# Eight fp32 products in place of 24 rounded ones for the first weight of a graph network

## The edit

W0's halves are no longer made: `high_of_w0`, `low(0, ...)` and the split of t for layer 0 go. ScalarE copies the turned t into `t32` in fp32, and the support is eight fp32 products of `t32` by the landed `raw`, row block 0 first. Eight chunks of counts, not twelve, precede the first of them. Four low halves of `wdst_r` (chunks 8 to 11) move from ScalarE to VectorE, some of ScalarE's chunks change their order, and the load of W2 waits for the support instead of the low halves of W0.

```diff
-LOW_BY_ACT = [0, 1, 2, 3, 8, 9, 10, 11, 12, 13]
+LOW_BY_ACT = [0, 1, 2, 3, 12, 13]
...
             for s in range(1, NW):
-                if s >= RAW:
-                    sp.wait_ge(wlo_made, PIECE * (s - RAW + 1))
+                if s == RAW:
+                    sp.wait_ge(sup_done, NH)
+                elif s > RAW:
+                    sp.wait_ge(wlo_made, PIECE * (s - RAW))
...
-            high_of_w0(0)
             for i in range(2):
                 act.wait_ge(turned, NH)
-                nc.scalar.activation(t_hi[:, 2 * i:2 * i + 2], t_ps[i][:].rearrange("p (c n) -> p c n", c=2),
-                                     ACT.Copy).then_inc(thi_made, 1)
-            high_of_w0(1)
+                nc.scalar.activation(t32[:, 2 * i:2 * i + 2], t_ps[i][:].rearrange("p (c n) -> p c n", c=2),
+                                     ACT.Copy).then_inc(t0_made, 1)
...
-            t_low(0)
             add_bias(0)
...
-            t_low(1)
-            low(0, 0)
-            low(0, 1)
+            wdst_low(4, 4)
             dve.wait_ge(rs_made, 1)
             dve.wait_ge(dn_made, 1)
             nc.vector.tensor_tensor(sup_scale[:], dn[:], rs[:, 0], ALU.mult).then_inc(sscale_made, 1)
-            wdst_low(4, 4)
+            wdst_low(8, 4)
...
-            count(12, 12)
+            count(12, 8)
...
-            pe.wait_ge(thi_made, 2)
-            pe.wait_ge(whi_made, PIECE)
-            times_weight(sup_ps, 0, 0, [(0, 0)], True, False)
-            count(24, 8).then_inc(counted, 1)
-            times_weight(sup_ps, 0, 1, [(0, 0)], True, False)
+            def support(h, c):
+                pe.wait_ge(t0_made, c // PC + 1)
+                pe.wait_ge((in_w0_first, in_w[0])[c // PC], 16)
+                return nc.tensor.matmul(sup_ps[h][:], t32[:, c, h * P:(h + 1) * P], raw[:, 0, c],
+                                        start=c == 0, stop=c == DC - 1)
+
+            support(0, 0)
+            count(20, 12).then_inc(counted, 1)
+            support(0, 1)
...
-            pe.wait_ge(tlo_made, 2)
-            for h in range(NH):
-                times_weight(sup_ps, 0, h, [(1, 0)], False, False)
-            for h in range(NH):
-                for c in range(DC):
-                    pe.wait_ge(wlo_made, c // PC + 1)
-                    mm = nc.tensor.matmul(sup_ps[h][:], t_hi[:, c, h * P:(h + 1) * P], w_lo[0][:, c],
-                                          start=False, stop=c == DC - 1)
-                mm.then_inc(sup_done, 1)
+            for h, c in ((0, 2), (0, 3), (1, 0), (1, 1), (1, 2), (1, 3)):
+                mm = support(h, c)
+                if c == DC - 1:
+                    mm.then_inc(sup_done, 1)
```

More of the change, by code:

```diff
@@ L52 @@
 CAST_W = (1,)
-ROUNDED_W = [s for s in range(NW) if s not in CAST_W]
+ROUNDED_W = [s for s in range(1, NW) if s not in CAST_W]
 B_SCALE = {k: 0.5 if k == 1 else 1.0 for k in range(1, K)}
@@ L177, in build @@
         whi_made, wlo_made = sem("whi_made"), sem("wlo_made")
-        turned, thi_made, tlo_made = sem("turned"), sem("thi_made"), sem("tlo_made")
+        turned, t0_made = sem("turned"), sem("t0_made")
         counted, adj_made, deg_done, deg_copied, dn_made, sscale_made = (sem(n) for n in (
@@ L272, in _ @@
         def _(act):
[L273 to L277, removed]
             def high(s):
@@ L333, in _ @@
                                      scale=sup_scale[:, h:h + 1]).then_inc(suphi_made, 1)
[L334 to L337, removed]
+            wdst(0, range(8, 12))
             act.wait_ge(mean1_made, 1)
@@ L346, in _ @@
                                      accum_out=x1_sq[:, h:h + 1]).then_inc(sq1_made, 1)
-            wdst(1, range(10, 11))
-            for c in (11, 12, 13):
+            for c in (12, 13):
+                wdst(0, range(c, c + 1))
                 wdst(1, range(c, c + 1))
-                wdst(0, range(c, c + 1))
+            wdst(0, range(14, 16))
             act.wait_ge(in_cols, 16)
@@ L364, in b_copy @@
                     nc.scalar.activation(b32[k][:, h], z_ps[k][h][:], ACT.Copy).then_inc(b32_made, 1)
-            wdst(0, range(14, 18))
+            wdst(0, range(16, 18))
             high(2)
@@ L440, in low @@
                                         w_hi[slot][:, part].bitcast(F32), ALU.subtract).then_inc(wlo_made, 1)
[L442 to L445, removed]
             def add_bias(h):
@@ L689, in low_wait @@
             def low_wait(s):
-                pe.wait_ge(wlo_made, PIECE * (s + 1))
+                pe.wait_ge(wlo_made, PIECE * s)
             def times_weight(ps, s, h, terms, first, last):
@@ L762, in _ @@
             weighted(0, 12)
-            pe.wait_ge(tlo_made, 2)
+            pe.wait_ge(t0_made, 2)
             for h in range(NH):
```

## The program it belongs to

```python
# layer 0
h = relu(layernorm(x))
support = h @ W0                                  # 256x512 by 512x512
adj = zeros(n, n).at[src, dst].set(1.0) + eye(n)
d = rsqrt(adj.sum(axis=1, keepdims=True))
x = x + (d * adj * d.T) @ support + bias
# layer 1: Chebyshev polynomials of degree 0 to 4
xn = layernorm(relu(layernorm(x))) * gamma + beta
prop(h) = segment_sum(norm_w[:, None] * h[src], dst)
T0, T1, Tk = xn, prop(xn), 2 * prop(T(k-1)) - T(k-2)
out = sum over k of Tk @ cheb_W[k].T + cheb_b
x = x + xn @ lin_W.T + lin_b + leaky_relu(out)
```

## The kernel as it stood

| what | value |
|---|---|
| median of 3 runs | 86.99 us |
| profiled execution, its time | 86.93 us |
| its span | 85.1 us |
| TensorE busy | 81.4 us (96%), 398 products |
| VectorE, ScalarE busy | 65.3 us, 48.2 us |
| granted TensorE clock | 9 tenths or more in all 40 slices |
| L827 (fp32, 128x256) in the trace | 2 records of 377 ns |
| products with w_hi or w_lo, L702 | 52, 52 and 44 records, mean 393 to 398 ns |

### One profiled run, no edit

The page is one execution under the profiler, slowest core; times in us unless marked ns, Lnnn a source line. Parts: engine busy times, 40 slices in busy tenths (PEclk is TensorE's granted clock), DMA queues, the critical chain, the costliest instruction groups (busy, mean ns, idle before and its releaser), DMA issues.

```text
span 85.1 us, 1181 instructions
## 1 busy us (share of the span) xinstructions
PE 81.4 (96%) x398; PEld 65.5 (77%) x398; DVE 65.3 (77%) x112; ACT 48.2 (57%) x92; POOL 9.7 (11%) x20
## 2 busy tenths in 40 slices
PE   5999999999999999999999999999999999999970
PEld 3779877874887776888888888888888888888960
DVE  3799998997995899999898053690487499796670
ACT  6097899678799799899900190650454220220400
POOL 6100613540026202000000030000000000000000
PEclk9999999999999999999999999999999999999999
DMA  0785379999999943799402750003920000000033
GB/s 15 257 269 221 81 185 389 400 402 384 375 404 413 402 154 108 233 398 322 178 0 23 264 206 0 0 0 43 368 82 8 0 0 0 0 0 0 0 123 123
DMA packets 6805, 14.54 MB, mean 171 GB/s; under 512 B 784, under 2 KB 1040, under 8 KB 6800
## 3 DMA queue, kind: packets, MB, share of 16 engines
q1 hardware_dynamic: 5152, 9.23, 34.2%
q0 software_dynamic: 1648, 5.24, 18.0%
HBM read 9.75 MB, written 0.52 MB: 121 GB/s over the span
## 4 chain that ended last, share of the span: by engine, by line
PE 88%; DVE 7%; issue 1%; DVEq 0%
PE bank L702 36%; PE bank L743 15%; PE bank L818 13%; PE bank L654 10%; PE bank L806 3%; PE bank L666 3%; PE bank L757 3%; DVE w_lo L439 3%; PE bank L727 2%; PE bank L672 2%; DVE t_hi L523 1%; DVE t L523 1%; DVE t_lo L533 1%; DVE wdst_r L426 1%; PE bank L718 1%
## 5 line engine op out<-in xcount | busy, mean ns | idle before, releaser
L439 DVE TENSOR_TENSOR w_lo<-raw,w_hi 128x1024 fp32r<-128x1024 f32 x14 | 16.4, 1219 | 0.0
L743 PE MATMUL bank<-wdst_r,src_r 128*128 128x512 f32 x64 | 15.3, 392 | 0.0
L301 ACT ACTIVATE wdst_r<-onehot,ew_hi 128x256 fp32r<-128x256 bf16 x32 | 13.9, 500 | 0.0
L743 PEld LDWEIGHTS bank<-wdst_r,src_r 128*128 128x128 f32 x64 | 11.9, 188 | 2.5
L702 PE MATMUL bank<-w_hi,t_hi 128*128 128x512 f32 x52 | 13.5, 397 | 0.0
L702 PE MATMUL bank<-w_hi,t_lo 128*128 128x512 f32 x52 | 13.1, 393 | 0.0
L702 PE MATMUL bank<-w_lo,t_hi 128*128 128x512 f32 x44 | 11.4, 398 | 0.1
L702 PEld LDWEIGHTS bank<-w_hi,t_lo 128*128 128x128 f32 x52 | 9.7, 188 | 2.1
L702 PEld LDWEIGHTS bank<-w_hi,t_hi 128*128 128x128 f32 x52 | 9.5, 188 | 2.2 <-issue 0.3
L293 ACT ACTIVATE w_hi<-raw 128x1024 fp32r<-128x1024 f32 x10 | 10.0, 1054 | 0.9 <-DMA raw<-wt 0.9
L702 PEld LDWEIGHTS bank<-w_lo,t_hi 128*128 128x128 f32 x44 | 8.2, 188 | 2.2 <-DVE w_lo L439 0.5
(11 more groups left out here) (110 smaller groups left out, 107.8 us busy)
## 6 DMA issues: line engine op xcount, KB each, us to landing
raw<-wt SPq DMA_DIRECT2D x6, 1024.0 KB, 5.7
src_r<-onehot POOLq DMA_DIRECT2D x2, 1024.0 KB, 10.5
src_r<-onehot POOLq DMA_DIRECT2D x4, 512.0 KB, 4.4
raw<-w SPq DMA_DIRECT2D x2, 512.0 KB, 5.3
w_hi<-wt POOLq DMA_DIRECT2D x1, 1024.0 KB, 8.8
x_sb<-x SPq DMA_DIRECT2D x2, 256.0 KB, 3.1
row_bias<-rows SPq DMA_DIRECT2D x1, 512.0 KB, 10.0
row_bias<-rows SPq DMA_DIRECT2D x1, 256.0 KB, 2.6
```

The source lines that it names most:

```text
L301: nc.scalar.activation(wdst_r[:, c, part], onehot[:, c // QUAD, 1, c % QUAD], ACT.Copy, scale=scale[:, c:c + 1]).then_inc(made, 1)
L439: nc.vector.tensor_tensor(w_lo[slot][:, part], raw[:, s % RAW, part], w_hi[slot][:, part].bitcast(F32), ALU.subtract).then_inc(wlo_made, 1)
L743: mm = nc.tensor.matmul(aw_ps[m][:], src_r[:, c % SRC_RING, m * P:(m + 1) * P], wdst_r[:, c].rearrange("p t n -> p (t n)"), start=c == 0, ...
```

## A guess before measuring

TensorE was taken to bound the kernel (81.4 of 85.1 us busy): +1.1 for W0's products - 0.25 at the aggregation = +0.85 us, a bit less if hand-overs shrink; forecast 87.75 us, 8 in 10 between 87.3 and 88.15.

## Measured

Run time went up by 1.1%.

The changed kernel takes 87.89 us (median of 4 runs, 87.80 to 87.96) where the kernel before takes 86.97 (86.81 to 87.09): the ratio is 1.0106, interval 1.009 to 1.0123, so it is 0.92 us slower. The profiled execution took 87.93 us with a span of 86.1. Two executions further down that lay over 1.5% above the fastest of their kernel (89.26 and 88.46 us) are left out of the times given.

The account below looks back on a forecast made before the run.

Parts of the forecast that it names:

- +1.1: W0's products on TensorE: eight fp32 products at 6.9 us replace 24 rounded ones at 5.78, a loss of 1.1 us.
- 0.86 for a product of 512 columns: Support on TensorE: estimated price of each fp32 product, 6.9 us in all; at only some 0.65 the kernel ends faster.
- One reading beside it: W0's rounded products before the change: about 0.3 of their 5.78 us is waiting for the low halves.
- What fell off ScalarE and VectorE: ScalarE and VectorE lose 2 rounded pieces and four subtractions, claimed to be time off the path.
- W2's load: Load of W2: starts some 2.5 us later, still long before its use.
- 0.25 us from an early row block 0: Aggregation: row block 0 finished some 3.4 us before block 1 shortens it from 2.34 to 2.1 us, gaining 0.25.
- The prediction's sum for the kernel after: Aggregation after block 1 ends: high half 0.69, low half 0.75, hand-overs some 0.2, two products 0.46, together 2.1 us.
- the split of the counts: Counts around the first fp32 product: they move but keep their number, one-hots ready early enough; no time priced.

## Looking back

### Why the prediction was right, and where two of its terms were not

**The main cause: TensorE pays more for eight fp32 products than for 24 rounded ones.** Between the degrees and the end of the support TensorE took 3.96 us for 16 rounded products before and 5.29 for six fp32 products after, without a break in either: +1.33 us, more than the whole loss of 0.92. The two are not the same work, since eight rounded products but only two fp32 ones stand ahead of the degrees. Over all of it, seven fp32 products on the chain took 0.86 + 5.27 us, and with some 0.87 for the one beside the adjacency that makes 7.0 against 5.78: about +1.2, an estimate, where the prediction had +1.1. With one of the eight fp32 products left out the kernel took 87.13 us, 0.76 less than the changed one, and this stretch of the chain was shorter by 0.86. The prediction had estimated 0.86 for a product of 512 columns by doubling the 0.43 of the one fp32 product with 256 columns; the first one measured 0.86, the six 0.88 each. A rounded product of the same columns costs 0.23, so three of them (0.69) are cheaper than one fp32 product. The Trainium skill, "FP8 and Floating Point Precision", section "TensorE Precision Notes", has a true FP32 product take four passes through the array. The trace comes near that as a price, 0.86 / 0.23 = 3.7, though it records two products and not four for each.

One reading beside it was wrong and changed nothing in the sum. The prediction put 0.3 of the 5.78 us down to waiting for W0's low halves. The 16 products behind the degrees start about 0.23 apart, but for 0.33 after the first, right through the point where the low halves come in; the rest is that first step and the length of the last product.

**What fell off ScalarE and VectorE bought nothing in this stretch**, as forecast: 3.6 and 2.2 us less busy time, with TensorE working without a break from 15.34 to 20.61 us. W2's load, issued 2.8 us later (20.63 for 17.87), shows nowhere on the chain, and the stretches behind the aggregation differ by 0.03.

**The step that failed: 0.25 us from an early row block 0.** The prediction read 0.5 us of waiting in the aggregation (2.34 us for products worth 1.84) and put it down to the two row blocks ending only 0.9 apart; with block 0 done 3.4 earlier it should have shrunk to 2.1. It measured 2.33. Already before, the wait was row block 1's own chain: its high half (0.69) on ScalarE, its low half (0.75) on VectorE, then two products. The prediction's sum for the kernel after has this very chain; it is short by its last term, since that pair takes 0.74 from start to end where the sum had 0.46. With block 0 made to end only one product ahead, the aggregation took 2.35 and the kernel 87.98 us, ratio 1.0105 beside 1.0106. With block 1's low half left out, it took 1.57: that half was on the chain. The time of that kernel, 87.40 us, decides nothing, since edge weights landed late in its profiled execution and may have in others.

**What made up for it: the split of the counts, which the prediction priced at nothing.** It said that the counts move but keep their number and that the one-hots are ready early enough. With twelve chunks of counts in front of the first fp32 product they are not: the one-hots of chunks 20 to 23 are ready at 10.4 us, and TensorE waits for them. With eight in front, the product starts at 10.33 and fills that wait. Putting the old split back alone cost 0.28 us (88.17), and the degrees started at 15.03 us and not 14.73. In the kernel before they started at 15.04. So 1.33 - 0.31 + 0.02 - 0.01 - 0.03 gives the +1.00 of the spans. The 0.31 holds for an execution like the profiled one, in which TensorE's products speed up from 0.21 to 0.11 us a count at 5.9 us. In the kernel with one fp32 product left out they did so at 6.8 us, and the degrees started at 14.96, 0.08 ahead of before. The prediction read its one-hots off a profile in which the counts, slow until 6.7 us, just kept clear of that wait.

That the total came out so close is in part luck: a gain of 0.25 that did not come and one of up to 0.3 that it had not priced cancel.

**What stays open.** With the four low halves back on ScalarE the kernel took 88.32 us, 0.43 more, since VectorE stood still for 0.47 us before the low half of t behind the aggregation, where the changed kernel has 0.04; it did the same (0.48) in the kernel with fp32 products alone (88.75 us). The profile names no releaser for this gap, and the kernel before, with these halves on ScalarE as well, has none. The subtraction needs only what VectorE itself had written by 31.36 us, 0.5 us before, so ScalarE is not what holds it; whether its place in the instruction stream does was not tested. So moving them kept the changed kernel from losing more; against the kernel before it gained nothing, and the cause of the gap isn't settled.

### What to carry to other kernels

On an engine that is busy without a break, price a change by what that engine runs: three rounded products at 0.23 us beat one fp32 product at 0.86, however much work off that engine's path the fp32 product saves. A wait behind the last of several parts is shortened by what follows that last part, not by finishing the others earlier. Work without open operands belongs where the engine would wait for its next input: the same fp32 product ahead of four chunks of counts and not behind them was worth 0.28 us by the medians, and less where TensorE itself was late.

### What the runs showed of the hardware that was not expected

From 1.06 us on TensorE ran products without a break, and the moment at which they came to twice the rate lay anywhere between 3.7 and 6.8 us in the eight profiles (records of 421 ns before it, 273 for a count after it), while the pages that give a clock show the full one from the first slice. An fp32 product of 512 columns appears as two records, each with its own weight load of 190 ns, and costs 0.86 us. In two kernels VectorE stood still for 0.47 and 0.48 us between a wait that had ended and the next subtraction, with no releaser in the profile, and in both this reached the end of the kernel. The moment at which the edge weights land moved the start of whole executions: VectorE could go on at 6.28 us in one profile, where in the changed kernel's it had gone on by 5.55.
